# Routing of a pair between the next pair's two minima, and a reordered prologue

**Trace summary.** One profiled execution on the slowest core, in us unless ns is written; L12 is line 12 of the kernel. 1 busy time (PEld: TensorE's weight loads), 2 busy tenths in 40 slices (PEclk: granted clock), 3 DMA queues, 4 the chain that ended last, 5 costly groups with the idle time before them and its releaser, 6 DMA issues.

```text
span 338.6 us, 7376 instructions
## 1 busy us (share of the span) xinstructions
PE 301.7 (89%) x1850; PEld 255.0 (75%) x1851; DVE 241.8 (71%) x802; ACT 182.6 (54%) x577; POOL 199.3 (59%) x383
## 2 busy tenths in 40 slices
PE   8898999999899989998998999999988876698960
PEld 8786989788787969796978888797967654476750
DVE  1453569797878788796978797987874656777770
ACT  2527565556656655655555556666554355366630
POOL 2641536575665848484757566584833644677772
PEclk9999999999999999999999999999999979799995
DMA  7663686151525333352615151533330054367620
GB/s 273 258 197 130 247 339 211 39 203 57 184 55 184 80 158 115 136 172 77 207 41 204 55 184 55 184 91 152 117 125 3 28 142 136 115 200 204 202 89 16
DMA packets 16279, 47.92 MB, mean 142 GB/s; under 512 B 2712, under 2 KB 11017, under 8 KB 13954
## 3 DMA queue, kind: packets, MB, share of 16 engines
q1 hardware_dynamic: 12322, 37.39, 32.8%
q0 software_dynamic: 3504, 8.96, 7.9%
q10 hardware_dynamic: 432, 1.33, 1.0%
HBM read 38.72 MB, written 9.38 MB: 142 GB/s over the span
## 4 chain that ended last, share of the span: by engine, by line
PE 56%; DVE 22%; issue 10%; DMA 4%; ACT 3%; POOL 2%; DVEq 1%; SPq 1%; POOLq 1%; ACTq 0%
PE bank L424 12%; PE bank L527 7%; PE bank L441 6%; PE bank L449 5%; PE bank L412 5%; DVE lg L888 4%; PE bank L356 4%; DVE st L796 3%; PE bank L392 3%; PE bank L378 3%; PE bank L368 2%; PE bank L347 2%; DMA xs<-in_x 2%; DVE x L854 2%; PE bank L431 2%
## 5 line engine op out<-in xcount | busy, mean ns | idle before, releaser
L1171 POOL DMA_INDIRECT routed_rows<-rowx,pos x32 | 32.0, 999 | 48.9 <-DVE pos L931 40.5
L424 PE MATMUL bank<-cx,qt 128*112 128x375 f32 x128 | 44.0, 486 | 6.6 <-DVE rowx L877 4.5
L441 PE MATMUL bank<-xpT,cx 128*128 128x112 f32 x384 | 45.4, 275 | 0.8 <-DVE x L854 0.8
L441 PEld LDWEIGHTS bank<-xpT,cx 128*128 128x128 f32 x384 | 45.2, 192 | 1.1 <-DVE x L854 1.0
L1136 POOL TENSOR_SCALAR ve<-mv 112x2 f32<-112x2 f32 x48 | 11.1, 231 | 57.3 <-DVE mv L804 56.2
L527 PE MATMUL bank<-wexp,ehT 128*128 x140 | 39.1, 406 | 4.0 <-ACT ehT L682 4.0
L1186 POOL DMA_INDIRECT out<-eo,eid x35 | 34.7, 990 | 13.2 <-issue 7.8
L424 PEld LDWEIGHTS bank<-cx,qt 128*112 128x112 f32 x128 | 21.3, 176 | 22.0 <-issue 8.6
L888 DVE SCALAR_TENSOR_TENSOR lg<-rowx,wrt 112x8 f32<-112x8 f32 x32 | 32.8, 1065 | 0.0
L449 PE MATMUL bank<-wvo,zT 128*112 128x264 f32 x128 | 31.2, 387 | 0.4 <-ACT zT L645 0.4
L638 ACT ACTIVATE h<-xs,nm,rs 112x256 f32<-112x256 f32 x32 | 17.5, 592 | 25.5 <-POOL nm L1141 25.5
(11 more groups left out here) (146 smaller groups left out, 718.6 us busy)
## 6 DMA issues: line engine op xcount, KB each, us to landing
cx<-in_ctxs SPq DMA_DIRECT2D x16, 1518.0 KB, 6.3
er_rows<-routed_rows SPq DMA_DIRECT2D x35, 130.0 KB, 2.5
xs<-in_x SPq DMA_DIRECT2D x16, 224.0 KB, 2.7
wexp<-in_w_expert SPq DMA_DIRECT2D x1, 2048.0 KB, 9.1
routed_rows<-padt POOLq DMA_DIRECT2D x2, 520.0 KB, 5.9
bexp<-in_b_expert SPq DMA_DIRECT2D x1, 1024.0 KB, 11.0
wfold<-in_w_fold ACTq DMA_DIRECT2D x1, 768.0 KB, 6.1
out<-eo,eid POOLq DMA_INDIRECT x35, 2.7
```

The lines of the kernel that those rows point to most:

```text
L424: m = pe.matmul(ps_xs[g], qt[:, c, g], cx[:, slot, g, NAT + c * S:NAT + (c + 1) * S], start=(c == 1), stop=(c == 0))
L441: m = pe.matmul(ps_z[c][:, g], cx[:, slot, g, n * D + c * P:n * D + (c + 1) * P], xpT[:, g, n], start=(n == 0), stop=(n == ST - 1))
L1171: pool.indirect_dma_start(out=scratch, out_offset=bass.IndirectOffsetOnAxis(ap=pos[:, slot, g:g + 1].bitcast(U32), axis=0), in_=row[:, slo ...
```

**Timings so far.**

| | before |
|---|---|
| median of 3 runs | 342.91 us (342.32 to 343.01) |
| profiled execution | 340.42 us |
| its span in the trace | 338.6 us |
| PE busy | 301.7 us (89%) |
| DVE busy | 241.8 us (71%) |
| POOL busy | 199.3 us (59%) |
| ACT busy | 182.6 us (54%) |
| mean granted PE clock | 0.977 |

**Task.**

```python
x = x + self_attn(layernorm(x), w_q, w_k, w_v)          # rope, causal softmax
x = x + cross_attn(ctx, ctx, layernorm(x), Wk, Wv, bv, Wq, bq, Wo, bo)
xt = layernorm(x).reshape(-1, 256)
logits = xt @ router_w.T + router_b
probs = softmax(logits); idx = argmax(logits); w = probs[idx]
y = (xt @ expert_w[idx].T + expert_b[idx]) * w
x = x + y
```

**Change tried.** On DVE the logits, maximum and differences of pair s - 1 go from the end of the step to a place between the two minima of the second scores of pair s, and the choice (key, index, one-hot) behind the second minimum; the means of the router's norm follow its sums at once. ACT takes the exponentials of the routing behind the second exponential of pair s, and in step 16 inside the first tiles. POOL takes the powers of the router's norm ahead of the scatter. In the prologue the load of pair 1 goes ahead of the second constants, the fold weights go from ACT's queue to SP's, PE takes the transposes of pair 1 ahead of the values of pair 0 and the transposed probabilities ahead of the router's output weights, and DVE instead of POOL adds the rotated keys of pair 0.

```diff
--- before.py
+++ after.py
@@ -279,6 +279,11 @@
                 tab[0:1, bass.ds(turn * TW, RING)], engines=(engine,), min_val=0, max_val=most,
                 skip_runtime_bounds_check_because="experts are clamped to E - 1, and a tile ends with its region at most")[1]
 
+        def rotated_part(eng, t, dst, done):
+            for c in range(HALF):
+                a = eng.tensor_tensor(dst[:, c].rearrange("p g t -> p (g t)"), t[:, 0, c], t[:, 1, 1 - c], ALU.add)
+            a.then_inc(done, 1)
+
         block = stack.enter_context(nc.Block())
 
 
@@ -306,8 +311,9 @@
             load_x(0, 0)
             sp.dma_start(cst[:, 0:K_COS], consts[:, 0:K_COS]).then_inc(l_ident, 16)
             sp.dma_start(wrt[:, :], w_router).then_inc(l_router, 16)
+            load_x(1, 1)
             sp.dma_start(cst[:, K_COS:], consts[:, K_COS:]).then_inc(l_cst, 16)
-            load_x(1, 1)
+            sp.dma_start(wfold[:, :, :, :].rearrange("p a c m -> p (a c m)"), w_fold).then_inc(l_fold, 16)
             sp.dma_start(wout[:, :, :].rearrange("p c m -> p (c m)"), w_out).then_inc(l_out, 16)
             sp.dma_start(bfold[:, :], b_fold).then_inc(l_bfold, 16)
             sp.dma_start(bout[:, :], b_out.to_broadcast([T, DX])).then_inc(l_bout, 16)
@@ -599,16 +605,16 @@
             pe.wait_ge(a_self, 1)
             first_product(0, 0)
             first_product(0, 1)
+            first_transposes(1)
             pe.wait_ge(a_vr, 1)
             first_v(0)
-            first_transposes(1)
             pe.wait_ge(l_fold, 16)
             fold_weights(0)
             first_scores(0)
             first_product(1, 0)
             first_product(1, 1)
+            first_probs_T(0)
             router_out()
-            first_probs_T(0)
             first_y(0)
             pe.wait_ge(a_fold, 1)
             pe.wait_ge(a_wor, 1)
@@ -627,7 +633,6 @@
         def _(act):
             act.dma_start(wself[:, :, :, :].rearrange("p a c m -> p (a c m)"), w_self).then_inc(l_self, 16)
             act.dma_start(wval[:, :, :].rearrange("p c m -> p (c m)"), w_value).then_inc(l_value, 16)
-            act.dma_start(wfold[:, :, :, :].rearrange("p a c m -> p (a c m)"), w_fold).then_inc(l_fold, 16)
             act.wait_ge(l_self, 16)
             act.activation(wself[:, 0], wself[:, 0], ACT.Copy, scale=-SCALE).then_inc(a_self, 1)
 
@@ -738,6 +743,8 @@
                         tile_norm(0, n)
                     for n in range(4):
                         tile(0, n)
+                        if n == 1:
+                            routing(s - 1)
                 if isinstance(s, int) and s == NP + 1:
                     tile(0, 6)
                 if live(s + 1):
@@ -750,6 +757,9 @@
                     evacuate(h1T[:, :, :, :], ps_T, pe_h1T, s + 3, pe_v, s + 2, a_h1T)
                 if live(s):
                     cross_probs(s, 1)
+                if live(s - 1) and not (isinstance(s, int) and s == NP):
+                    routing(s - 1)
+                if live(s):
                     for g in range(G):
                         evacuate(xpT[:, g], ps_xpT[g], pe_xpT, s * G + g + 1, pe_z, s * HALF, a_xpT)
                     evacuate(zT[:, 0], ps_z[0], pe_z, s * HALF + 1, pe_o, s, a_z)
@@ -761,16 +771,14 @@
                     values(s + 2, k)
                 if live(s + 1):
                     evacuate(h2T[:, :, :, :], ps_T, pe_h2T, s + 2, pe_qt, (s + 1) * HALF, a_h2T)
-                if live(s - 1):
-                    routing(s - 1)
                 if isinstance(s, int) and s == NP:
                     tile(0, 4)
                     tile(0, 5)
 
             norm(0, 0, 0, h1, lambda g: xs[:, 0, g, E:], a_h1, pe_h1T)
             evacuate(h1T[:, :, :, :], ps_T, pe_h1T, 1, pe_v, 0, a_h1T)
+            norm(1, 0, 1, h1, lambda g: xs[:, 1, g, E:], a_h1, pe_h1T)
             router_values()
-            norm(1, 0, 1, h1, lambda g: xs[:, 1, g, E:], a_h1, pe_h1T)
             values(0, 0)
             evacuate(h1T[:, :, :, :], ps_T, pe_h1T, 2, pe_v, 1, a_h1T)
             fold_queries()
@@ -901,8 +909,9 @@
                 wait(dve, a_er, p * G)
                 dve.tensor_tensor(dif[:, :, :], lg[:, :, :], mxr[:, :, :].to_broadcast([T, G, E]), ALU.subtract
                                   ).then_inc(d_dif, 1)
+
+            def route_key(p):
                 dve.wait_ge(d_dif, p + 1)
-
                 dve.scalar_tensor_tensor(out=key[:, :, :], in0=dif[:, :, :], scalar=0.0, in1=falling,
                                          op0=ALU.is_ge, op1=ALU.mult).then_inc(d_key, 1)
                 dve.wait_ge(d_key, p + 1)
@@ -1036,12 +1045,11 @@
 
                     cross_residual(s - 1, 1 - k, 16 + (half - 1 + k) * 16 * G)
                     router_norm(s - 1, 1 - k)
+                    norm_means(s - 1, 2)
                 if live(s + 2):
                     deviation(s + 2, k)
                 if live(s + 1):
                     first_min(s + 1)
-                if isinstance(s, int) and s == NP:
-                    norm_means(s - 1, 2)
                 if live(s - 2):
                     route_rows(s - 2, k)
                     route_row(s - 2, k)
@@ -1049,10 +1057,14 @@
                     cross_min(s, 0)
                 if live(s + 1):
                     first_sum(s + 1)
+                if live(s - 1):
+                    router_bias(s - 1, 1 - k)
+                    router_max(s - 1)
+                    route(s - 1)
                 if live(s):
                     cross_min(s, 1)
-                if live(s - 1) and not (isinstance(s, int) and s == NP):
-                    norm_means(s - 1, 2)
+                if live(s - 1):
+                    route_key(s - 1)
                 if live(s + 1):
                     first_residual(s + 1, 1 - k)
                 if live(s):
@@ -1071,10 +1083,6 @@
                     starts.extend(table(tab_b, 0, mybir.EngineType.DVE, (E - 1) * D))
                     for n in range(4):
                         tile(0, n, 16, starts)
-                if live(s - 1):
-                    router_bias(s - 1, 1 - k)
-                    router_max(s - 1)
-                    route(s - 1)
                 if live(s + 3):
                     first_norm(s + 3, 1 - k, (half + k) * 16 + 32)
                     norm_means(s + 3, 0)
@@ -1083,15 +1091,17 @@
 
             first_norm(0, 0, 16)
             norm_means(0, 0)
-            centred_router()
             dve.wait_ge(d_mv[0], 1)
             first_norm(1, 1, 16)
             norm_means(1, 0)
+            centred_router()
             own_constants()
             deviation(0, 0)
+            deviation(1, 1)
             rotate(0, 0)
             rotate(0, 1)
-            deviation(1, 1)
+            dve.wait_ge(d_tk, 1)
+            rotated_part(dve, tk, kr, g_k)
             first_min(0)
             rotate(1, 0)
             rotate(1, 1)
@@ -1145,10 +1155,7 @@
                 for t, dst, ready, done in ((tq, qr, d_tq, g_q), (tk, kr, d_tk, g_k)):
                     wait(pool, ready, p + 1)
                     wait(pool, pe_s, p)
-                    for c in range(HALF):
-                        a = pool.tensor_tensor(dst[:, c].rearrange("p g t -> p (g t)"), t[:, 0, c], t[:, 1, 1 - c],
-                                               ALU.add)
-                    a.then_inc(done, 1)
+                    rotated_part(pool, t, dst, done)
 
             def with_bias(p, slot):
                 wait(pool, d_x1, p + 1)
@@ -1191,13 +1198,11 @@
             def step(s, k, half):
                 if live(s + 2):
                     powers(s + 2, 0, k)
-                if isinstance(s, int) and s == NP:
+                if live(s - 1):
                     powers(s - 1, 2, 1 - k)
                 if live(s - 2):
 
                     scatter(s - 2, k, 16 + (half - 1) * 16 * G)
-                if live(s - 1) and not (isinstance(s, int) and s == NP):
-                    powers(s - 1, 2, 1 - k)
                 if live(s + 1):
                     powers(s + 1, 1, 1 - k)
                 if live(s):
@@ -1213,7 +1218,8 @@
             powers(0, 0, 0)
             pool.wait_ge(g_rs[0], 1)
             powers(1, 0, 1)
-            rotated(0)
+            pool.wait_ge(d_tq, 1)
+            rotated_part(pool, tq, qr, g_q)
             padding_rows(0)
             padding_rows(1)
             rotated(1)
```

**After the run.** The edit saved 4.7% of the run time.

The changed kernel takes 326.13 us (median of 4 runs, 325.57 to 327.07), the kernel before 342.62 us: a ratio of 0.9526 (95% interval 0.9493 to 0.9558), or 16.5 us less. Ratios are taken from the executions in the fast state alone, so they can differ a little from the quotient of two medians. The forecast was 335.5 us with a range down to 331; the direction was right and the size less than half of what came.

The account below looks back on a forecast made before the run. PE was taken to set the pace, busy 30.27 of 31.52 us per two pairs; 342.9 - 6 (steps) - 2 (tail) - 0.7 (prologue) = 334.2, stated as 335.5 us since not every wait would vanish, range 331 to 340.5.

Parts of the forecast that it names:

- The main cause: Steady steps: PE waits 0.94 us every second step for rowx, late because lg takes DVE 2.44 us beside POOL's additions.
- The size of the gain in the steps: Steady steps: about 1.1 of 1.25 us of PE idle per two pairs falls away, about 6 us over six double steps.
- The gap between the minima: Between DVE's two minima: lg, mxr and dif take about 1.0 us, the second minimum comes 0.3 to 0.7 us later.
- The feared way to the slower side: Between the minima: lg still takes 2.44 us, transposes slip some 2 us per pair, near 355 us; chance of slower 0.09.
- The tail: After the last pair: about 2.5 us of PE's 2.96 us stall go, tables come some 0.6 us later, net 2.
- The prologue: Before the steps: an earlier load of pair 1 and the key rotation on DVE give about 0.7 us.

Follow-up runs that it names:

- the routing alone: The changed kernel with the old prologue (order of loads and of every engine) put back: 327.01 us, ratio 0.9622 to the kernel before at 340.81.

**Why the prediction was right in direction and too small.**

**The main cause, right.** It said that PE loses time because the previous pair's evacuation comes late, and that this is late because DVE spends 2.44 us on two tiny logit operations while POOL runs its additions. That holds: with nothing changed but POOL's additions held back until those two operations are through, the kernel took 329.78 us against 340.81 (ratio 0.9667, 0.9602 to 0.9731), and two steps took 29.5 to 29.95 us instead of 31.5. The whole change gives 29.25. So the collision, and not the routing's place as such, cost most of the 16.5 us; the new place is one way out of it.

**The size of the gain in the steps, wrong.** This is the step that failed: "about 1.1 us of the 1.25 per two pairs falls away: over six double steps about 6 us". It took PE's busy time, 30.27 us of 31.52, for the work that must remain. But two steps fell by 2.27 us, to 29.25: PE's busy time shrank by 1.02 us for the same matmuls at the same clock, besides the 1.25 us of idle time. From the second scores of pair 0 to those of pair 15 the steps gave 13.2 us instead of 6.

The late evacuation cost PE time at two places. Timeline of PE and DVE around the second scores that start at 123.19 us, kernel before:

```profile
121.23 1.02 PE L378 MATMUL bank<-kr,qr 128*112 128x112 f32 x8
...
123.92 0.27 DVE L840 CUSTOM_DVE_ANT_0 sm<-bank,cst 112x112 f32<-112x112 f32 x1 [0.21 <-issue]
...
127.85 0.92 PE L356 MATMUL bank<-h1T,wself 128*128 128x224 f32 x4
```

and around those that start at 117.88 us, changed kernel:

```profile
118.35 0.28 DVE L848 CUSTOM_DVE_ANT_0 sm<-bank,cst 112x112 f32<-112x112 f32 x1 [0.37 <-PE bank L384]
...
122.28 0.92 PE L362 MATMUL bank<-h1T,wself 128*128 128x224 f32 x4
```

The first place is the wait itself. The second scores started 1.96 us after the matmuls ahead of them (121.23 to 123.19), and 1.33 us in the next step (137.23 to 138.56), against 0.86 us in the changed kernel (117.02 to 117.88): 1.57 us lost in two steps, where the idle entries said 0.94 and 0.30. The second place lies behind it, and the prediction had no term for it. DVE, still at work on the late evacuation and its sums, began the self attention's softmax (sm) 0.73 us after the second scores instead of 0.47, and PE came to the next projection (L356, now L362) 4.66 us after them instead of 4.40. In the step before it was 4.81 us instead of 4.38. These 0.7 us in two steps show as busy time, not as a wait of PE. The kernel before with the new prologue alone shows it by itself in the step of pair 13: there the evacuation started 1.69 us ahead of the second scores instead of 0.99, PE came to that projection 4.38 us after them instead of 5.13, and the step took 14.62 us instead of 15.37.

The floor could have been read before. The first step has no routing of an earlier pair. Timeline of PE, kernel before, the second scores of pairs 0 and 1:

```profile
30.14 2.69 PE L424 MATMUL bank<-cx,qt 128*112 128x375 f32 x8
...
44.45 2.69 PE L424 MATMUL bank<-cx,qt 128*112 128x375 f32 x8
```

That is 14.31 us a step with the same matmuls but the five small ones of the ranks, against 15.76 in the steady steps: 1.45 us a step to be had at most. From the second scores of pair 1 to those of pair 14 (44.45 to 247.78) 13 steps took 203.3 us, so some 17 us in all were to be had, less what the ranks need. The steady step now takes 14.63.

**The gap between the minima, right, with some luck.** The second minimum was to come 0.3 to 0.7 us later, absorbed by PE's other work. From the first minimum to the second it is 0.36 us more (1.35 instead of 0.99), but the first now starts 1.66 us after the second scores instead of 1.92, which the prediction had not counted on, so the second came after 3.01 us instead of 2.91. The feared way to the slower side, logits held up between the minima, is real if POOL keeps its old order: with the scatter put back ahead of the powers the kernel took 401.32 us in its one run.

**The tail, wrong in its net gain.** The stall of 2.96 us, in which PE waited for ACT to get past the last pair's routing, is gone: PE's waits for that evacuation are now 0.5 us at the longest. But the first tile's matmuls started 14.41 us after the last pair's second scores instead of 13.11, 1.3 us later where 0.6 had been put down. Timeline of DVE and POOL, changed kernel, at the early tables:

```profile
253.89 0.62 DVE L961 TENSOR_TENSOR_SCAN cum<-cst,til 1x8 f32<-1x8 f32 x1
...
254.36 1.47 POOL L1164 TENSOR_TENSOR x1b<-x,bvo 112x264 f32<-112x264 f32 x2
254.55 0.66 DVE L995 SCALAR_TENSOR_TENSOR w<-cum,cst 1x8 f32<-1x8 f32 x1
...
255.24 0.62 DVE L997 SCALAR_TENSOR_TENSOR w<-til,w 1x8 f32<-1x8 f32 x1
```

These took 0.16, 0.15 and 0.15 us before: the last pair's additions, now earlier, run into the tables. From the last second scores to the end the kernel before took 77.1 us, the changed kernel 76.6 and 78.5 in its two traces: no net gain of 2 us is visible there, and differences of that size between executions hide a smaller one. At the fifth tile's product, the one that had stood 2.96 us, the changed kernel was 1.8 us ahead (20.52 us after the last pair's second scores instead of 22.35), at the last tile's 0.3 us (63.68 instead of 63.96). Where it lost the rest again is not shown.

**The prologue, right in sign and too small.** It put down 0.7 us. With the new prologue alone the kernel took 0.9922 of its time (0.9886 to 0.9959), about 2.7 us less by the ratio and 2.0 by the medians. In its trace the first second scores started 1.3 us earlier, and 1.1 us more came in two later steps, after the same collision happened to be milder once. One trace says little about the start, though: with the old prologue the first second scores came at 30.14, 30.42 and 31.45 us in three traces, with the new one at 28.85, 29.52, 30.45 and 30.66 in four. How much of the 16.5 us the prologue gives beside the new routing stays open: the routing alone measured 0.9622 (0.9572 to 0.9671) on one chip, and the whole change 0.9526 (0.9493 to 0.9558) and 0.9487 (0.9445 to 0.9529) on two occasions beside other runs of the kernel before.

**What to carry to other kernels.**

An engine's busy time is no floor for the time: here 1.02 us of it per two steps went when a late operation of another engine came earlier. Look for a stretch of the same trace in which the suspected wait is absent and take its length as the floor. Where a tiny operation takes far longer in one stretch than in another, look at what the neighbouring engine runs in those very nanoseconds; moving either side out of the way, here by one wait or by a new place, took 11 and 13 us out of the steps. When an operation is moved into a gap, move what it depends on too, or the gap closes.

**What was not expected of the hardware.**

A DVE operation on two SBUF tensors was held by POOL's additions for longer than one addition lasts. The longest lg took 2.03 us and ended with the qr additions, so it was held through most of the three that precede that end, each of 0.64 to 0.73 us (1.27 and 1.45 us by two). The Trainium skill, page "SBUF — State Buffer", section "SBUF: two separate sides", says that whichever of the two starts first has the shared port pair for its whole instruction, and that the other is fully blocked. The hold measured here spans several instructions of POOL, and the measurement decides.

The outcome changed with a few tenths of a microsecond in the start: the two lg operations took 2.44 us when they started 0.27 us behind the first addition, and 0.85 us when they started 0.64 us behind it.

PE's granted clock fell in the prologue in two of the four traced executions with the new prologue. In the first trace of the change, after PE had waited 0.57 us for ACT ahead of 8.79 us, the clock was 0.55 of 2.4 GHz on average from 11.2 to 15 us, and this cost about 1.7 us: the same three groups of matmuls (L362, L353, L374) took 2.33, 0.95 and 1.91 us instead of 1.75, 0.61 and 1.15 in the trace of the kernel before with the new prologue alone.
